# Bias rows added to the residual by accumulating DMAs instead of by TensorE products

## The edit

TensorE's product with the bias row is gone from every A and every D tile. GpSimd adds `bo[i]` to the whole of `xs` with one accumulating DMA as soon as `xs` has been loaded, and adds `m_b2[i]` to a tile of `xs` with one accumulating DMA per tile as soon as the layer norm of its A has read it. VectorE waits for the first before its first A, and for the tile's own before each D. The source of each is one DRAM row of 2 KB, read once for every row that is written. `stack` and its loads stay as they were.

```diff
@@ gpsimd, after the coefficient gathers @@
+            with pool.Fori(0, NB) as i:
+                pool.wait_ge(s["x_in"], 16 * (i + 2))
+                pool.sem_inc(s["gate"], 1)
+                pool.dma_start(xs, A["L0_gnn_bo"][ds(i, 1), :].unsqueeze(1).broadcast_to([TR, NT, D]),
+                               accum_op=ALU.add).then_inc(s["bo_added"], 16)
+                for t in range(NT):
+                    pool.wait_ge(s["y_ready"], ln_base(i) + LNQ["A", t] + 1)
+                    pool.sem_inc(s["gate"], 1)
+                    pool.dma_start(xs[:, t, :], A["L0_gnn_m_b2"][ds(i, 1), :].broadcast_to([TR, D]),
+                                   accum_op=ALU.add).then_inc(s["b2_added%d" % (t % 5)], 16)
@@ tensor, out_mm @@
                     dst = ps_a[n % 2][0:TR, :]
-                    mm(dst, condS[0:KK, t * TR:(t + 1) * TR], stack[0:KK, j, :], True, False)
                     for k in range(KC):
-                        last = mm(dst, lhs(k), w[:, k, :], False, k == KC - 1)
+                        last = mm(dst, lhs(k), w[:, k, :], k == 0, k == KC - 1)
                     last.then_inc(s["wo_ps"], 1)
@@ vector, ahead of the addition of an A or D tile @@
                             dve.wait_ge(s["ln_t"], nb + n - 3)
+                            if kind == "A" and t == 0:
+                                dve.wait_ge(s["bo_added"], 16 * (i + 1))
+                            if kind == "D":
+                                dve.wait_ge(s["b2_added%d" % (t % 5)], 32 * i + 16 * (t // 5) + 16)
```

More of the change, by code:

```diff
@@ L276, in graph_kernel @@
         rgx_idx rgx_in rgx_unc rgx_oh rgx_coef rgx_ps rgx_acc rel_ps rel_read pos_ready pos_out
-        rg_stats rg_std out_ready out_done0 out_done1 dve_pro dve_cnt dve_head dve_ln dve_fin dve_rgt pool_pro gate"""
+        rg_stats rg_std out_ready out_done0 out_done1 bo_added b2_added0 b2_added1 b2_added2 b2_added3 b2_added4 dve_pro dve_cnt dve_head dve_ln dve_fin dve_rgt pool_pro gate"""
         s = {n: sem(n) for n in names.split()}
```

## The program it belongs to

```python
for i in range(4):
    y = cond_layer_norm(x, cond, s1_w[i], s1_b[i], b1_w[i], b1_b[i])
    y = sparse_attention(y, ...)            # ends in  out @ wo[i] + bo[i]
    x = x + y
    y = cond_layer_norm(x, cond, s2_w[i], s2_b[i], b2_w[i], b2_b[i])
    y = relu(y @ m_w1[i] + m_b1[i]) @ m_w2[i] + m_b2[i]
    x = x + y
# then: x = layernorm(x0 + x); x = layernorm(x + relational_conv(x))
```

## Where the time went without the edit

| | |
|---|---|
| median of 3 runs | 2591.37 us (2589.91 to 2598.06) |
| profiled execution | 2584.97 us, its span 2582.8 us |
| PE busy in the span | 2331.5 us (90%) |
| DVE busy | 1229.2 us (48%) |
| ACT busy | 738.4 us (29%) |
| POOL busy | 427.9 us (17%) |
| products with `stack` (bias, scale and shift rows together) | 240, median 377 ns each |
| second part of block 0 (628 to 757 us) | PE 124.44 us busy of 129 |

### One profiled run, no edit

The page is one execution under the profiler, slowest core; times in us unless marked ns, Lnnn a source line. Parts: engine busy times, 40 slices in busy tenths (PEclk is TensorE's granted clock), DMA queues, the critical chain, the costliest instruction groups (busy, mean ns, idle before and its releaser), DMA issues. The chain is left out here.

```text
span 2582.8 us, 37856 instructions
## 1 busy us (share of the span) xinstructions
PE 2331.5 (90%) x12852; PEld 1795.8 (70%) x12853; DVE 1229.2 (48%) x2584; ACT 738.4 (29%) x1025; POOL 427.9 (17%) x494
## 2 busy tenths in 40 slices
PE   1777499999989999998999999899999959999998
PEld 0667388887558888655888865588886546666664
DVE  7878843334554333454443346434334544445442
ACT  0121144443115444311444431244442120010000
POOL 5555551000000000000000000000000035444440
PEclk9988699999999999999999999999999989999999
DMA  1211010003000000300000030000015144444441
GB/s 23 86 28 32 3 15 13 12 3 108 16 26 13 12 12 15 96 21 22 13 12 12 22 89 21 22 13 12 12 42 171 42 132 134 122 114 132 117 127 41
DMA packets 84557, 126.72 MB, mean 49 GB/s; under 512 B 20233, under 2 KB 45867, under 8 KB 84249
## 3 DMA queue, kind: packets, MB, share of 16 engines
q1 hardware_dynamic: 63033, 71.78, 9.4%
q0 software_dynamic: 21376, 53.14, 7.9%
HBM read 109.10 MB, written 18.08 MB: 49 GB/s over the span
## 5 line engine op out<-in xcount | busy, mean ns | idle before, releaser
L748 PE MATMUL ps<-hbuf 128*125 128x125 bf16 (+2 forms) x5200 | 714.4, 293 | 73.6 <-DVE hbuf L1146 32.6
L748 PEld LDWEIGHTS ps<-hbuf 128*125 128x125 bf16 (+2 forms) x5200 | 632.8, 177 | 185.9 <-issue 82.6
L1271 DVE CUSTOM_DVE_ANT_0 hbuf<-ps,arena 125x1250 f32<-125x1250 f32 x160 | 233.5, 1459 | 335.2 <-PE ps L748 335.2
L652 ACT ACTIVATE hbuf<-hbuf,small 125x1250 f32<-125x1250 f32 x160 | 214.2, 1339 | 340.6 <-DVE small L1276 340.6
L556 POOL CAST idx<-ed 128x5 int32 x40 | 8.1, 203 | 1714.6 <-DMA x_dram<-xs 1701.5
L562 POOL DMA_INDIRECT hbuf<-x_dram,idx x200 | 193.3, 967 | 218.1 <-PE ps L748 180.6
L748 PE MATMUL ps<-y_hi,w_hi 128*128 128x500 f32 (+1 forms) x576 | 213.5, 371 | 13.3 <-DVE y_lo L1200 11.1
L664 ACT ACTIVATE hbuf<-ps 125x1250 f32<-125x1250 f32 x160 | 194.7, 1217 | 45.3 <-PE ps L910 44.4
L748 PE MATMUL ps<-y_lo,w_hi 128*128 128x500 f32 (+1 forms) x576 | 205.7, 357 | 0.0
L748 PE MATMUL ps<-y_hi,w_lo 128*128 128x500 f32 (+1 forms) x576 | 205.7, 357 | 0.0
L910 PEld LDWEIGHTS ps<-ident,hbuf 125*125 125x125 f32 x1600 | 196.9, 188 | 6.7
(11 more groups left out here) (180 smaller groups left out, 2735.5 us busy)
## 6 DMA issues: line engine op xcount, KB each, us to landing
xs<-x_dram SPq DMA_DIRECT2D x4, 2500.0 KB
x_dram<-xs SPq DMA_DIRECT2D x40, 250.0 KB
w<-in_L_gnn_m_w SPq DMA_DIRECT2D x8, 1024.0 KB
arena<-in_L_gnn_bases SPq DMA_DIRECT2D x8, 1024.0 KB, 13.8
hbuf<-in_L_gnn_wq SPq DMA_DIRECT2D x16, 256.0 KB
hbuf<-in_L_gnn_wk SPq DMA_DIRECT2D x16, 256.0 KB
hbuf<-in_L_gnn_wv SPq DMA_DIRECT2D x16, 256.0 KB
w<-in_L_gnn_wo SPq DMA_DIRECT2D x4, 1024.0 KB
```

Source lines behind the costliest of these rows:

```text
L652: act.activation(S[0:TR, t % 2], S[0:TR, t % 2], ACT.Exp, bias=nmx[:, t:t + 1], scale=SCALE, accum_out=den[:, t:t + 1]).then_inc(s["exped" ...
L748: return pe.matmul(o_, l_, r_, start=start, stop=stop)
L1271: dve.tensor_tensor_reduce(out=S[0:TR, t % 2], in0=ps_s[0:TR, 0:N], in1=Lb[:, t, :], scale=1.0, scalar=-3.0e38, op0=ALU.add, op1=ALU.max, ...
```

## Timing with the edit

The kernel now needs 5.3% more time.

The changed kernel takes 2728.51 us (median of 4 runs, 2727.31 to 2729.62) against 2590.93 us before: a ratio of 1.0528, 95% interval 1.0509 to 1.0548. That is 138 us slower, some 34 us in each of the four blocks. (The kernel before was timed once more with this one, hence 2590.93.)

What follows compares the result with a forecast made beforehand. TensorE sets the pace in a block's second part, busy 124.44 of 129 us. Removed products give 13 us, cancelled by about 14 us of delay from bo's DMA: 2594 us against 2591, range 2574 to 2650.

Steps and rivals of the forecast that it cites:

- The gain of the products: TensorE, second part of a block: 80 bias products of 0.22 us gone, at most 17.6 us, counted as 13 us.
- The number of engines: DMA of bo: taken to run on all engines at double time, ending near 619.
- the likeliest case: DMA of bo on all engines at double time: ends near 619, delays each block, cancels the 13 us gain.
- one to two times a plain write: DMA of bo: assumed cost of an accumulating write, which also reads its destination; no row prices it.
- the strongest way to the other side: bo's DMA on a third of engines, double time, 40 us or more: 15 us wait per block, 2638 us; slower 0.39.
- The delay on all engines: Weight batch on the critical path: bo's DMA competes from 610, 3 to 4 us per block, about 14 in four.
- The per-tile additions of `m_b2`: GpSimd's 250 KB DMAs per tile: four steps, over 20 us, available for each; no wait expected.

## Afterwards

### Why the prediction was wrong

**The main cause.** The one DMA per block that adds `bo` to the whole residual is all of the loss. With `bo` alone back on TensorE the kernel took 2582.8 us, against 2728.5 with the change and 2592.8 before. That DMA runs on five of the sixteen DMA engines, and each of its 1250 rows takes one of them for 176 ns: 250 rows or 44 us for each, and 46.4 us from issue to landing when it is alone. It starts 26 us after the load of the residual is issued, and in the kernel before TensorE had its weights 47 us and VectorE made its first addition 51 us after that load (block 0), so only 21 and 25 us are free. Beside the weights, which need the same five engines too, the DMA took 59.6 us: in that block the weights came 21 us late, and the residual was ready for VectorE's first addition 35 us late.

**The gain of the products.** I counted 13 us for 80 products of 0.22 us, less what new waits take back. The price of one product holds for the forty of the second MLP product: with only these gone, the kernel was 10 us faster by the medians (interval 7 to 13 us), and the traces show 1.8 us a block for ten products in the three blocks that have a successor. For the forty of the attention output no run shows a gain: from VectorE's first addition on, a block with all twenty products gone was 0.9 us shorter in the changed kernel, and 1.6 us with `bo`'s DMA cut in two. A part of what is missing in the changed kernel is the clock: after its second wait TensorE took 4.95 us for eight products that take 3.60 at full clock.

**The number of engines: the step that failed.** My forecast of 2594 us rested on `bo`'s DMA getting all sixteen engines. I had read that the load of the same 125-partition tile runs on a third of the engines, 0.34, and then built the likeliest case on all of them. The DMA of `bo` has the same 125 partitions and filled 0.36. Cut into two DMAs over 112 and 13 partitions it filled 0.88 while it was alone, landed in 24.5 us and not 59.6, and the kernel took 2638.2 us. The row that I had quoted decided this; the loads that fill all engines are those of weights over 128 partitions. The Trainium skill, DMA: Bandwidth & Descriptors, in the section on why a DMA increments its semaphore by 16, has the divisor rule that makes five engines of 125 partitions, and these runs agree with it: a share of 0.36, and 0.88 with 112.

**Adding costs twice.** I assumed one to two times a plain write. It was two: 176 ns for an added 2 KB row and 85 for a plain one. With the same DMA overwriting instead of adding the kernel took 2669.7 us. Joined to the third of the engines, this upper bound is the case that I called the strongest way to the other side. It is the mechanism that came, but I gave it a time that was 90 us too short.

**The size of that case.** For it I gave 15 us a block and 2638 us; it was 34 us. The term that was mis-sized was the landing: I had 40 us, and it was 46.4 alone and 59.6 beside the weights, for which that case had no term. Each packet of `bo` takes an engine for 176 ns, about twice as long as a packet of the same size of the weights, and the two share the five engines. So the weights suffer as well: in block 0 the batch took 36 us and not 15. The Trainium skill, DMA: Bandwidth & Descriptors, in the section on queues, rings and completion order, says that an engine goes round its queues packet by packet. The run that overwrote instead of adding fits this: its packets are as long, some 170 ns, and TensorE's wait for the batch was the same, 90.8 against 88.9 us in all. In the changed kernel the delay of the weights lies within the longer wait for `bo`; in the run that overwrote, where VectorE did not wait for `bo`, it alone put the first additions 20 to 24 us back.

**The delay on all engines.** Even for the case that I took as likeliest I was too low. I put 3 to 4 us of delay per block, 14 us in all (2591 - 13 + 14 is 2592, and not quite the 2594 that I wrote); spread over all engines, as two DMAs over 112 and 13 partitions, it delayed the weight batch by 12.2 us per block. I had it end at 619, 9 us after the batch is issued, and took only a part of those 9 us for the delay; its later part landed 24.5 us after its issue, some 20 us after the batch's.

**What was right.** The per-tile additions of `m_b2` are free: 4.1 us each inside four steps, no wait of VectorE names them.

**Alternatives that fell.** The source row that is read 1250 times is not it: with 1250 different rows the DMA took 59.4 us and the kernel 2723.8. Nor is it the sharing with the weights by itself: with the DMA held back until they had landed, TensorE started on time, VectorE waited 49 to 71 us, and the kernel took 2779.9 us. Adding alone is not it either: with the five engines and plain overwriting the kernel was still 77 us slower than before.

### What to carry to other kernels

Before putting a DMA between two others, find how many engines it will get, from the share and rate of a transfer of the same shape in the trace, and count its engine time against the gap that it must fit in, and against the next batch that uses those engines. An addition in flight cost twice a copy here. The same idea in small pieces that have four steps of slack cost nothing; as one 2.5 MB piece in front of the first use it cost 34 us a block, where the ten products it replaced are at most 2.2 us.

### What the runs showed of the hardware that I had not expected

- TensorE's clock makes each wait longer than it looks. While TensorE stood still the granted clock fell to 0.50 (1.2 GHz) and was 0.52 in the first 5 us of its work after that; the first eight products after the wait took 6.30 us where they take 3.60 at 2.4 GHz. After the next wait they took 4.95.
- A plain write of rows that lie side by side in a partition was sent as 4096-byte packets, the adding one as 2048-byte packets. So leaving out the addition about halved the engine time (227 to 124 us in block 0), while a single packet stayed as long (176 and 169 ns).
- Over 125 partitions at once the adding DMA of `bo` brings the software queue 16064 packets in four blocks for 5000 rows (43200 less the 27136 without it); as 112 and 13 partitions it brings 5248. The extra ones are mostly of 8 bytes and 8 ns. In block 0 they take 23 us of engine time beside the 227 us of the rows, so less than 5 us of the landing if they run on the same five engines (an estimate). What they are for was not tried.
